# LayerNorm statistics of half of x: from two ScalarE passes to bn_stats on VectorE

### What does this kernel compute?

```python
def _layernorm(x, axis=-1, eps=1e-05):
    m = jnp.mean(x, axis=axis, keepdims=True)
    v = jnp.var(x, axis=axis, keepdims=True)
    return (x - m) / jnp.sqrt(v + eps)
...
k = _crucial_k(C)                       # 154 of 256 channels
_, topk_idx = jax.lax.top_k(cm, k)      # for every column of every batch of the context
...
crucial_features = crucial_channels * x
subcrucial_features = subcrucial_channels * x
c_max = jnp.max(crucial_features, axis=1, keepdims=True)
c_avg = jnp.mean(crucial_features, axis=1, keepdims=True) * (C / k)
s_max = jnp.max(subcrucial_features, axis=1, keepdims=True)
s_avg = jnp.mean(subcrucial_features, axis=1, keepdims=True) * (C / (C - k))
...
x = x + _L0_xattn_ref(_layernorm(x, axis=-1), ctx_4096, ...)
x = x + _L0_ffn_ref(_layernorm(x, axis=-1), ...)
x = x + _L1_xattn_ref(_layernorm(x, axis=-1), ctx_4096)
x = x + _L1_ffn_ref(_layernorm(x, axis=-1), ...)
```

### What was edited?

For the second half (h = 1), ScalarE no longer makes the Copy and the Square with row sums. VectorE runs bn_stats on each 512 columns, joins the two with bn_aggr, and writes the negated mean into `mean_x` and 1,024 times the variance into `x_sq`, in every round between the features and the double steering step. GpSimd waits for both engines' statistics.

```diff
             def sum_x_rows(b):
-                for h in range(CH):
-                    act.wait_ge(x_loaded[b % 2][h], 16 * (b // 2) + 16)
-                    if b >= 1 and h == 0:
-                        act.wait_ge(x_mean, b)
-                        act.wait_ge(x_stats, b)
-                    act.activation(x_seen[h][:, :], x_in[b % 2][h][:, :], ACT.Copy,
-                                   accum_out=x_sum[:, h:h + 1]).then_inc(x_summed_up, 1)
+
+                act.wait_ge(x_loaded[b % 2][0], 16 * (b // 2) + 16)
+                if b >= 1:
+                    act.wait_ge(x_mean, b)
+                    act.wait_ge(x_stats, b)
+                act.activation(x_seen[0][:, :], x_in[b % 2][0][:, :], ACT.Copy,
+                               accum_out=x_sum[:, 0:1]).then_inc(x_summed_up, 1)
 
             def square_x_rows(b):
-                act.wait_ge(x_summed_up, CH * b + CH)
-                act.activation(mean_x[:, CH * b:CH * b + CH], x_sum[:, :], ACT.Copy, scale=-1.0 / D).then_inc(x_mean, 1)
+                act.wait_ge(x_summed_up, b + 1)
+                act.activation(mean_x[:, CH * b:CH * b + 1], x_sum[:, 0:1], ACT.Copy, scale=-1.0 / D).then_inc(x_mean, 1)
                 if b >= 1:
                     act.wait_ge(x_eps, b)
                 act.wait_ge(x_mean, b + 1)
-                for h in range(CH):
-                    last = act.activation(x_seen[h][:, :], x_in[b % 2][h][:, :], ACT.Square,
-                                          bias=mean_x[:, CH * b + h:CH * b + h + 1], accum_out=x_sq[:, h:h + 1])
-                last.then_inc(x_stats, 1)
+                act.activation(x_seen[0][:, :], x_in[b % 2][0][:, :], ACT.Square, bias=mean_x[:, CH * b:CH * b + 1],
+                               accum_out=x_sq[:, 0:1]).then_inc(x_stats, 1)
...
             def scale_and_shift(b):
                 cols = slice(CH * b, CH * b + CH)
                 pool.wait_ge(x_stats, b + 1)
+                pool.wait_ge(x_stats_v, b + 1)
...
+            def second_half_stats(b):
+                rows = x_in[b % 2][1]
+                dve.wait_ge(x_loaded[b % 2][1], 16 * (b // 2) + 16)
+                for k in range(2):
+                    last = dve.bn_stats(x_bn[:, k, :], rows[:, k * HALF:(k + 1) * HALF])
+                link(last)
+                link(dve.bn_aggr(x_mv[:, :], x_bn[:, :, :]))
+                if b >= 1:
+                    dve.wait_ge(x_eps, b)
+                hold(dve.tensor_scalar(mean_x[:, CH * b + 1:CH * b + 2], x_mv[:, 0:1], -1.0, None, ALU.mult))
+                dve.tensor_scalar(x_sq[:, 1:2], x_mv[:, 1:2], float(D), None, ALU.mult).then_inc(x_stats_v, 1)
...
                     features(q)
+                if real(b):
+                    second_half_stats(b)
                 if b == 0:
                     make_band(0)
```

More of the change, by code:

```diff
@@ L149, in phase_channels @@
         half_power = sb("half_power", [P, 1], F32, scope)
+        x_bn = sb("x_bn", [P, CH, 6], F32, scope)
+        x_mv = sb("x_mv", [P, 2], F32, scope)
         x_sum = sb("x_sum", [P, CH], F32, scope)
@@ L185, in phase_channels @@
             sem(n) for n in ("x_summed_up", "x_mean", "x_stats", "x_eps", "x_rstd", "x_shift", "x_normed"))
+        x_stats_v = sem("x_stats_v")
         x_turned, c_turned, keys_copied = (sem(n) for n in ("x_turned", "c_turned", "keys_copied"))
```

### Where does the old version spend its time?

One profiled execution on the slowest core, in us unless ns is written; L12 is line 12 of the kernel. 1 busy time (PEld: TensorE's weight loads), 2 busy tenths in 40 slices (PEclk: granted clock), 3 DMA queues, 4 the chain that ended last, 5 costly groups with the idle time before them and its releaser, 6 DMA issues.

```text
span 673.6 us, 10406 instructions
## 1 busy us (share of the span) xinstructions
PE 498.8 (74%) x3202; PEld 340.4 (51%) x3202; DVE 494.9 (73%) x1556; ACT 410.4 (61%) x1026; POOL 219.5 (33%) x273
## 2 busy tenths in 40 slices
PE   4363675656337033553899999999999999999996
PEld 4263574556237032432565656565566556655542
DVE  2867979998899946565878778777887787665441
ACT  4999989998986178455455465547554734333210
POOL 1202624462375633015152233322522433322220
PEclk9656656675565555767999999999999999999999
DMA  8235263302117858356858749768598586583411
GB/s 295 118 124 104 76 137 126 107 20 63 60 35 173 196 106 218 91 126 141 126 157 171 187 99 205 163 158 162 130 194 176 128 157 142 112 155 77 80 43 51
DMA packets 182482, 87.36 MB, mean 130 GB/s; under 512 B 170752, under 2 KB 170752, under 8 KB 182416
## 3 DMA queue, kind: packets, MB, share of 16 engines
q1 hardware_dynamic: 182272, 86.09, 54.7%
q10 hardware_dynamic: 144, 0.52, 0.2%
HBM read 40.45 MB, written 8.39 MB: 72 GB/s over the span
## 4 chain that ended last, share of the span: by engine, by line
PE 49%; DVE 9%; ACT 2%; issue 1%; DMA 0%; POOL 0%; DVEq 0%; ACTq 0%
PE pair_ps L939 32%; PE bank L939 10%; PE l_small L939 3%; PE q_small L939 3%; DVE resid L1497 2%; DVE turned_ps L1492 2%; PE turned_ps L1230 1%; DVE resid L1415 1%; DVE nl_lr L994 1%; PE q_small L1236 1%; PE pair_ps L1230 1%; DVE pair_ps L1492 1%; ACT nl_hr L989 1%; ACT turned_ps L986 1%; DVE nl_st L968 0%
## 5 line engine op out<-in xcount | busy, mean ns | idle before, releaser
L312 ACT ACTIVATE compared<-keys,lower 128x256 bf16<-128x256 f32 x256 | 125.9, 494 | 13.3 <-DVE lower L674 9.4
L939 PE MATMUL pair_ps<-base_hi,nf_hi 128*128 128x512 f16 x256 | 97.1, 379 | 2.6 <-DVE resid L1415 2.6
L939 PE MATMUL pair_ps<-base_lo,nf_hi 128*128 128x512 f16 x256 | 97.0, 379 | 0.0
L939 PE MATMUL pair_ps<-base_hi,nf_lo 128*128 128x512 f16 x256 | 97.0, 379 | 0.0
L524 PE MATMUL sums_ps<-ones,xn 128*128 128x1 f32 x256 | 55.7, 352 | 36.4 <-DVEq L812 25.4
L524 PEld LDWEIGHTS sums_ps<-ones,xn 128*128 128x128 f32 x256 | 55.2, 332 | 37.2 <-issue 26.2
L1177 POOL TENSOR_TENSOR resid<-resid,bias_bc 128x1024 f32<-128x1024 f32 x16 | 37.7, 2354 | 61.8 <-ACT nf_hr L989 61.8
L1331 ACT ACTIVATE gate<-mask,coef,dcoef 128x128 f32<-128x128 uint8 x128 | 50.6, 481 | 0.8 <-PEq L108 0.8
L976 POOL TENSOR_SCALAR nf_ve<-nf_mv 128x1 f32<-128x1 f32 x16 | 3.6, 227 | 136.6 <-DVE nf_mv L971 136.6
L312 ACT ACTIVATION_READ_ACCUMULATOR compared<-keys,lower 128x1 f32 x256 | 48.0, 187 | 0.0
L530 PE MATMUL sums_ps<-n_good,ones 128*128 128x1 f32 x16 | 4.7, 362 | 55.0 <-DVE steps_down L727 34.2
(11 more groups left out here) (262 smaller groups left out, 1548.1 us busy)
## 6 DMA issues: line engine op xcount, KB each, us to landing
x_in<-in_x_dram SPq DMA_DIRECT2D x16, 512.0 KB, 4.3
x_in<-in_ctx_dram SPq DMA_DIRECT2D x16, 512.0 KB, 4.4
resid<-in_x_dram SPq DMA_DIRECT2D x16, 512.0 KB, 4.3
out_dram<-resid SPq DMA_DIRECT2D x16, 512.0 KB, 3.2
c_in<-in_ctx_dram SPq DMA_DIRECT2D x15, 512.0 KB, 6.3
keys<-in_L_ffn_W_base_dram SPq DMA_DIRECT2D x8, 512.0 KB, 4.2
c_in<-in_ctx_dram ACTq DMA_DIRECT2D x1, 512.0 KB, 4.8
cruc<-in_L_ffn_A_dram SPq DMA_DIRECT2D x1, 512.0 KB, 8.9
```

The source lines that it names most:

```text
L312: last = act.activation(compared[b % 2][:, u, :], keys[b % 3][:, u, :], ACT.Sign, bias=lower[b % 3][:, u:u + 1], accum_out=signs[b % 3][:, ...
L939: last = pe.matmul(acc, w, m, start=(first and n == 0), stop=(final and n == len(pairs) - 1))
```

### How fast was the old version?

| | before |
|---|---|
| time, median of 3 | 673.95 us |
| the profiled execution: time / span | 675.43 / 673.6 us |
| VectorE busy, whole span | 494.9 us (73%) |
| ScalarE busy, whole span | 410.4 us (61%) |
| TensorE busy, whole span | 498.8 us (74%) |
| GpSimd busy, whole span | 219.5 us (33%) |
| VectorE / ScalarE busy, 73.5 to 96.4 us | 19.16 / 20.37 us |
| VectorE / ScalarE busy, 119.3 to 142.2 us | 21.49 / 22.81 us |
| VectorE / ScalarE busy, 142.2 to 165.1 us | 19.51 / 20.59 us |

### What happened to the run time?

Slower: a run takes 1.3% more time than it did.

The changed kernel takes 682.08 us (median of 4 runs, 681.14 to 683.99), the kernel before 673.45 us (median of 4 runs, 672.05 to 675.2). The ratio is 1.013, with a 95% interval of 1.0097 to 1.0164: slower by 8.6 us.

What follows compares the result with a forecast made beforehand. The prediction took VectorE's serial order to set the pace from the third round of the selection on. Its terms, 10.5 us added less 2 us saved, made 8.5 us slower: 682.5 us, range 677 to 688 us.

Steps and rivals of the forecast that it cites:

- VectorE sets the pace, and ScalarE's saving only lengthens its waits: Selection from the third round on: VectorE waits 8.0 us for its own issue; ScalarE's 2.2 us a round becomes waiting for `lower`.
- The new work costs 1.75 us a call: VectorE, each round: two bn_stats at 0.68 us, one bn_aggr at 0.21 us, two one-column operations estimated at 0.1 us each.
- In rounds 0 and 1 the new work hides, and ScalarE's saving of round 0 brings 2 us: Rounds 0 and 1: VectorE's waits absorb the addition; ScalarE's round 0 saving arrives, about 2 us, round 1's is lost.
- Six rounds at 1.75 us make 10.5 us: Rounds 2 to 7: the new work stands in VectorE's serial order ahead of the double steering, lengthening each round, 10.5 us.
- The delay reaches the end: End of selection: lateness delays the second phase by as much, since it begins with coefficients from VectorE's tail.

### Why was the prediction right, and where it was not?

**Main cause: the 1.75 us of new work a round stand in VectorE's serial order, and VectorE, not ScalarE, sets the pace of rounds 2 to 7 of the selection.** VectorE's rounds, without its idle times, went from 129.98 to 137.18 us in sum over six rounds, 7.2 us of the 8.6 measured. With the new work on VectorE alone, ScalarE's work left whole, the kernel took 1.0145 times the time before, as slow as the change with 1.013. With ScalarE's relief alone (the second half's statistics left uncomputed) it took 0.997 times, 2.1 us less. The forecast of 682.5 us met the measured 682.08 us, though two of its terms were wrong and cancelled.

- *VectorE sets the pace, and ScalarE's saving only lengthens its waits.* Right. ScalarE's waits for `lower`, the trial level that VectorE computes, went from 8.0 to 20.4 us between 73 and 211 us, while VectorE waited for no count of ScalarE. (Before the change VectorE's idle time there was 8.9 us and not the 8.0 of the forecast: 0.9 us of it stood in the features, also without a wait.) ScalarE looked saturated, 22.81 of 22.9 us busy in one round, but that work filled a round whose length VectorE set: taking 2.2 us a round from it brought 0.5 us a round.
- *The new work costs 1.75 us a call: 0.68 us for each bn_stats, 0.21 us for the bn_aggr, 0.1 us for each small operation.* Right: the call lasts from 96.67 to 98.42 us. Running the bn_stats twice added 1.33 us to each round.
- *In rounds 0 and 1 the new work hides, and ScalarE's saving of round 0 brings 2 us.* Wrong. That was read from two waits of VectorE for ScalarE in round 1, 2.08 and 3.69 us. The first one did hide the new work of round 1 (it fell to 0.40 us). But in round 0 VectorE has no gap between 22.3 us and the end of the two filter bands that it builds, and the first of the two counting passes that it waits for in round 1 had itself waited for VectorE's `lower` (1.55 us), which stands behind those bands and came later by the new call of round 0. Round 1's steering came 1.53 us later instead of 2 us earlier. With ScalarE's relief alone, the saving of round 0 was worth 0.1 us. This term missed by 3.5 us.
- *Six rounds at 1.75 us make 10.5 us.* Oversized: the work grew by 7.2 us, 1.2 us a round. The forecast held GpSimd's behaviour fixed. Before the change GpSimd waited for ScalarE's statistics, and its normalisation ran into VectorE's small operation on `steps_down`, which took 0.58 to 0.86 us; after, GpSimd had them in time and was done when VectorE came to that operation, which took 0.22 us. That is 3.0 us in six rounds. With the normalisation held back so that both engines met again, two such operations took 1.55 us more, and the kernel took 1.0243 times the time before instead of 1.013. Either side is enough to avoid the meeting, ScalarE's shorter work or VectorE's longer round: each half of the change did it alone, in six and in five of the six rounds.
- *The delay reaches the end.* Right in the main: the selection's last operation came 7.04 us later in the profiled execution. The profiled executions differ by 5.7 us in all and the medians by 8.6 us. That of before, 675.43 us, was at the long end of its runs, and the second phase took 423.0 us in it, while it took between 420.6 and 423.6 us in six traces whatever the change. A one for one passing on of the delay is therefore seen in the medians only.

At round 7 the traces give 1.5 + 7.2 - 0.5 (shorter idle times) = 8.2 us, where the forecast had -2 + 10.5 = 8.5 us. The nearness is luck in part.

### What carries over to other kernels?

An engine with no idle time may still not be the one that sets the pace: look at who waits for whom, and whether the other one ever waits back. A wait of A for B says that B is late there, not that B's own work made it late; follow B's wait once more before you count a saving. And when work moves between ScalarE and VectorE, look at what GpSimd does at the new moment.

### What did the runs show of the hardware?

- GpSimd's normalisation (two tensor_scalar of 1,024 columns, 1.2 us each) and a VectorE operation with two SBUF inputs exclude each other, and the later one waits: an operation on 56 columns took 0.86 us instead of 0.22. VectorE gets in between the two. It goes in the other direction too: GpSimd's operation on two columns took 1.71 us before the change and ended with VectorE's 2.29 us operation on `shut`, while the like took 0.19 us where nothing stood against it.
- Eight max operations with one SBUF input took 2.71 us with the normalisation beside them and without it. But one tensor input is no safeguard by itself: a tensor_scalar of 384 f32 columns, with one tensor input and one scalar per row, took 1.22 us instead of 0.41 beside the same normalisation in round 0 of the kernel before.
- VectorE stalls behind the branch of `settle`, the function that checks a key and makes the mask, for 0 to 4.85 us, without waiting for anything that the profile shows. The idle times of VectorE between rounds 1 and 7 were 11.7 to 17.2 us in the six traces (2.8 to 3.7 us of it a wait for ScalarE). In the two kernels with the most work on VectorE (bn_stats run twice, the normalisation held back) they were 4.1 and 2.4 us under those of the change, and with the new work but ScalarE's left whole 1.4 us over. That is up to half of the effect under study. An instruction queue (q14) moved a packet of 0.01 MB in each of the three such stalls before 160 us in the kernel before, and none in the two rounds without one (108 to 110.3 and 129.7 to 132.1 us). But with bn_stats run twice two rounds had a packet within 1 us of that place (91.37 and 168.67 us) and no stall, so the cause stays open. The Trainium skill, "Runtime: NRT & Kernel Launch", section "Instruction fetch mechanics", says that a taken branch to a target outside the loaded window must first fetch it. No run here left the branch out, so whether that is this stall was not tried.
